# An attention-and-FFN layer on eight cores: the table-decode work is dealt anew over the stages

## The chip, the cores and the metric

The kernel runs on the eight NeuronCores of one Trainium2 chip. Each core has five engines with instruction streams of their own: TensorE (PE), VectorE (DVE), ScalarE (ACT), GpSimd (POOL) and SyncE (SP, which here only issues DMAs). They meet only at semaphores. The metric is the device time of one execution in microseconds, that of the slowest of the eight cores.

## What is computed

```python
xn = layernorm(x)                                   # x: (2, 4096, 2048) fp32
# attention, linear, 16 heads of 128
Q = relu(xn @ Wq.T + bq) * decay;  K = relu(xn @ Wk.T + bk) * decay;  V = xn @ Wv.T + bv
KV = einsum('bhnd,bhne->bhde', K, V);  Ksum = K.sum(axis=2)
Z = 1.0 / (einsum('bhnd,bhd->bhn', Q, Ksum)[..., None] + 1e-6)
attn = (einsum('bhnd,bhde->bhne', Q, KV) * Z) @ Wo.T + bo
# feed-forward, weights given as 4-bit indices into a table of 16 values
gate = xn @ lut[gate_idx].T;  up = xn @ lut[up_idx].T     # idx: (5504, 2048)
ffn = (silu(gate) * up) @ lut[down_idx].T                 # idx: (2048, 5504)
out = x + attn + ffn
```

## The kernel before

Each core takes one of the two batches and a quarter of its rows (1024 tokens, eight tiles of 128) for the output, but computes K, V and their products over all 4096 rows of its batch (32 tiles), so that no core needs another. The cores exchange nothing, and each decodes all of the three feed-forward matrices for itself.

**The units.** The three index matrices are cut into 43 chunks each (`IC = 43`) of 128 x 2048, 129 pieces in all, numbered k = 0 to 128 (`NITER`): gate and up alternate through k = 0 to 85, and down follows as k = 86 to 128 (`g_mat_ic`, line 28). I call the decoding of one piece a unit. It has a part on POOL, `g_front(gpsimd, k)` (line 136): start the load of piece k+1's indices into `gi`, cast piece k from int8 to bf16 into `gb` (line 133), and, when DVE is done, store the result `wt` to DRAM (line 162). And it has a part on DVE, `g_vec(vector, k)` (line 142): for each of the 16 table values compare and scale (lines 150 and 152) and add up in `wt` (line 155). There is one `gb` and one `wt`, so `g_vec(k)` waits for the cast of k and until the stores of all earlier pieces have landed (`s_go`), and the cast of k waits for `g_vec(k-1)`.

**The stages** are blocks of code; in each, every engine waits at the start until all engines have finished the block before. A list for each stage says which units it carries.

- Load: Wk and Wv go to SBUF as bf16.
- A, list `GA`, 32 tiles, one unit in each: DVE reduces tile t (L184), then, for tile t-1, computes the statistics and `xn` (L215), and then does its unit. ACT, in its order for iteration t: square of tile t (L188), square root and copy for t-1 (L202, L211), and for tile t-2 the copies of the transposes (L426), of K (L430) and of V (L435) out of PSUM. PE: transposes (L452), K and V projections (L462, L474), the products KV and Ksum (L483, L488). At the end DVE copies KV (L399).
- B1, `GB1`, the core's own eight tiles: layernorm and transposes, one unit a tile.
- B2, `GB2`, Q: ACT casts Wq, PE computes 32 groups of 17 matmuls into four PSUM buffers, DVE applies the relu (L663), counts `u` from 1 to 32 and does a unit after every fourth.
- B3, `GB3`, attention: eight tiles, short work on PE, ACT and DVE, then two units one behind the other.
- B5a, `GB5a`, output projection: two halves of Wo, the second loaded when PE has done the first; 16 groups into two PSUM buffers; for each, DVE does a unit and then the copy to `woacc` (L871).
- B4, `GB4`, gate and up: 43 chunks. SP loads the chunk's decoded weights into `w1sb` and `w2sb` (one buffer each) when PE is done with the chunk before; PE does 4 groups of 16 matmuls (L925, L931), ACT the silu (L946), DVE two multiplies (L958) and then a unit. PE may run at most two chunks ahead of DVE's multiplies.
- Last stage (B5b), `GB5b`, down: four passes of two tiles. In each pass SP loads all 43 chunks of the decoded down matrix (two buffers), PE does 8 matmuls for each (L1052) and adds `woacc` (L1060), and DVE adds the residual (L1003), for which SP loads `xo`. The load of a chunk waits until its unit's store has landed. DVE does the six units k = 123 to 128 first; these are the chunks 37 to 42 of down.

Of the kernel before, what the change touches and what calls it, by code (L numbers as in the profile page):

```python
# [20 lines left out]
NT = 32  # L21
OT = 8
DC = 16
IC = 43
NITER = 3 * IC
# [8 lines left out]
def build():  # L34
# [38 lines left out]
    with es0:  # L73
# [62 lines left out]
        def g_front(gpsimd, k):  # L136
            if k + 1 < NITER:
                g_dma_idx(gpsimd, k + 1)
            g_cast(gpsimd, k)
            g_out(gpsimd, k)  # L140
# [30 lines left out]
                _vi += 1  # L171
        NVEC = _vi

        GA = list(range(0, 32))
        GB1 = list(range(32, 40))
        GB2 = list(range(40, 48))
        GB3 = list(range(48, 64))
        GB5a = list(range(64, 80))
        GB4 = list(range(80, 123))
        GB5b = list(range(123, NITER))  # L180

        def ln_vec_sum(vector, x_t, pb):
            b = 16 * pb
# [178 lines left out]
        with nc.Block() as blk:  # L362
# [10 lines left out]
            @blk.vector  # L373
            def _(vector):
                bwait(vector)
                for t in range(NT + 1):
                    if t < NT:
                        vector.wait_ge(s_xp[t % 2], XA[t % 2] + 16 * (t // 2 + 1))
                        i = ln_vec_sum(vector, xt[t % 2], t % 2)
                        inc(i, "s_ve", s_ve, 1)  # L380
                        assert C["s_ve"] == vsumA(t)
                    u = t - 1
                    if 0 <= u < NT:
                        vector.wait_ge(s_sc, spreA(u))
                        i = ln_vec_stats(vector, u % 2)
                        inc(i, "s_ve", s_ve, 1)
                        vector.wait_ge(s_sc, smidA(u))
                        i = ln_vec_recip(vector, u % 2)
                        inc(i, "s_ve", s_ve, 1)
                        vector.wait_ge(s_sc, spostA(u))  # L390
                        if u > 0:
                            vector.wait_ge(s_mm, mA(u - 1, 2))
                        i = ln_vec_xn(vector, xt[u % 2], xn_bf, u % 2)
                        inc(i, "s_ve", s_ve, 1)
                        assert C["s_ve"] == vxnA(u)
                        g_vec(vector, GA[u])
                vector.wait_ge(s_mm, mA(NT - 1, 11))
                for b in range(4):
                    i = vector.tensor_copy(KV_sb[:, b * 512 : (b + 1) * 512], ps_kv[b][:])  # L399
                    inc(i, "s_ve", s_ve, 1)  # L400
                i = vector.tensor_copy(Ksum_sb[:], ps_ks[:])
                inc(i, "s_ve", s_ve, 1)
                bdone(vector)
# [90 lines left out]
            @blk.gpsimd  # L494
            def _(gpsimd):
                bwait(gpsimd)
                for t in range(NT):
                    g_front(gpsimd, GA[t])
                bdone(gpsimd)

        BB[0] += 1
# [23 lines left out]
        with nc.Block() as blk:  # L525
            @blk.sync
            def _(sync):
                bwait(sync)
                for t in range(OT):
                    if t >= 1:  # L530
                        sync.wait_ge(s_ve, vB1(t - 1, 4))
                    d = sync.dma_start(out=xtb1[0][:], in_=xo[t * 128 : (t + 1) * 128, :])
                    inc(d, "s_x0", s_xp[0], 16)
                bdone(sync)

            @blk.scalar
            def _(scalar):
                bwait(scalar)
                for t in range(OT):
                    scalar.wait_ge(s_ve, vB1(t, 1))  # L540
                    i = ln_scalar_pre(scalar, xtb1[0], t % 2)
                    inc(i, "s_sc", s_sc, 1)
                    scalar.wait_ge(s_ve, vB1(t, 2))
                    i = ln_scalar_mid(scalar, t % 2)
                    inc(i, "s_sc", s_sc, 1)
                    scalar.wait_ge(s_ve, vB1(t, 3))
                    i = ln_scalar_post(scalar, t % 2)
                    inc(i, "s_sc", s_sc, 1)
                bdone(scalar)

            @blk.vector
            def _(vector):
                bwait(vector)
                for t in range(OT):
                    vector.wait_ge(s_xp[0], XB1[0] + 16 * (t + 1))
                    i = ln_vec_sum(vector, xtb1[0], t % 2)
                    inc(i, "s_ve", s_ve, 1)
                    vector.wait_ge(s_sc, sB1(t, 1))
                    i = ln_vec_stats(vector, t % 2)
                    inc(i, "s_ve", s_ve, 1)  # L560
                    vector.wait_ge(s_sc, sB1(t, 2))
                    i = ln_vec_recip(vector, t % 2)
                    inc(i, "s_ve", s_ve, 1)
                    vector.wait_ge(s_sc, sB1(t, 3))
                    i = ln_vec_xn(vector, xtb1[0], xnb1, t % 2)
                    inc(i, "s_ve", s_ve, 1)
                    for g in range(2):
                        vector.wait_ge(s_mm, mB1(t, 1 + g))
                        dst = xnT_own[:, g * 8 : (g + 1) * 8, t * 128 : (t + 1) * 128]
                        i = vector.tensor_copy(dst, ps_trb[:].rearrange("p (a b) -> p a b", a=8))  # L570
                        inc(i, "s_ve", s_ve, 1)
                    g_vec(vector, GB1[t])
                bdone(vector)

            @blk.tensor
            def _(tensor):
                bwait(tensor)
                for t in range(OT):
                    tensor.wait_ge(s_ve, vB1(t, 4))
                    for g in range(2):  # L580
                        if g == 1:
                            tensor.wait_ge(s_ve, vB1(t, 5))
                        elif t > 0:
                            tensor.wait_ge(s_ve, vB1(t - 1, 6))
                        for kk in range(8):
                            dc = g * 8 + kk
                            i = tensor.transpose(ps_trb[:, kk * 128 : (kk + 1) * 128],  # L587
                                                 xnb1[:, dc * 128 : (dc + 1) * 128], eye_sb[:])
                        inc(i, "s_mm", s_mm, 1)
                bdone(tensor)  # L590

            @blk.gpsimd
            def _(gpsimd):
                bwait(gpsimd)
                for t in range(OT):
                    g_front(gpsimd, GB1[t])
                bdone(gpsimd)

        BB[0] += 1
# [12 lines left out]
        with nc.Block() as blk:  # L612
# [43 lines left out]
            @blk.vector  # L656
            def _(vector):
                bwait(vector)
                u = 0
                for qc in range(H):  # L660
                    for h2 in range(2):
                        vector.wait_ge(s_mm, MB2 + u + 1)
                        i = vector.tensor_scalar(Q_sb[:, qc, h2 * 512 : (h2 + 1) * 512],  # L663
                                                 ps_q[u % 4][:], 0.0, None, ALU.max)
                        inc(i, "s_ve", s_ve, 1)
                        u += 1
                        if u % 4 == 0 and (u // 4 - 1) < len(GB2):
                            g_vec(vector, GB2[u // 4 - 1])
                bdone(vector)

            @blk.gpsimd
# [28 lines left out]
        with nc.Block() as blk:  # L700
# [50 lines left out]
            def _(vector):  # L751
                bwait(vector)
                for t in range(OT):
# [4 lines left out]
                    for bb in range(4):  # L758
# [6 lines left out]
                        i = vector.drain()  # L765
                        inc(i, "s_ve", s_ve, 1)
                    for g in range(2):
# [1 line left out]
                        dst = attnOT[:, g * 8 : (g + 1) * 8, t * 128 : (t + 1) * 128]  # L769
                        i = vector.tensor_copy(dst, ps_tr3[:].rearrange("p (a b) -> p a b", a=8))  # L770
                        inc(i, "s_ve", s_ve, 1)
                    g_vec(vector, GB3[2 * t])
                    g_vec(vector, GB3[2 * t + 1])
                bdone(vector)

            @blk.gpsimd
# [24 lines left out]
        with nc.Block() as blk:  # L801
# [61 lines left out]
            @blk.vector  # L863
            def _(vector):
                bwait(vector)
                u = 0
                for hf in range(2):
                    for t in range(OT):
                        g_vec(vector, GB5a[u])
                        vector.wait_ge(s_mm, MB5a + u + 1)  # L870
                        i = vector.tensor_copy(woacc[:, t, hf * 1024 : (hf + 1) * 1024], ps_w[u % 2][:])  # L871
                        inc(i, "s_ve", s_ve, 1)
                        u += 1
                bdone(vector)
# [25 lines left out]
        with nc.Block() as blk:  # L900
# [51 lines left out]
            def _(vector):  # L952
                bwait(vector)
                for ic in range(IC):
                    for h2 in range(2):
# [4 lines left out]
                                                 ps_u[ic % 2][:, h2 * 512 : (h2 + 1) * 512],  # L960
                                                 ALU.mult)
                        inc(i, "s_ve", s_ve, 1)
                    g_vec(vector, GB4[ic])
                bdone(vector)

            @blk.gpsimd
# [21 lines left out]
        with nc.Block() as blk:  # L988
# [5 lines left out]
            @blk.vector  # L994
            def _(vector):
                bwait(vector)
                for k in GB5b:
                    g_vec(vector, k)
                for p in range(4):
                    vector.wait_ge(s_mm, MB5 + (p + 1) * (IC + 1))  # L1000
                    vector.wait_ge(s_xo, 16 * 2 * (p + 1))
# [5 lines left out]
            @blk.gpsimd  # L1007
            def _(gpsimd):
                bwait(gpsimd)
                for k in GB5b:  # L1010
                    g_front(gpsimd, k)
                for p in range(4):
                    for t2 in range(2):
                        t = 2 * p + t2
# [116 lines left out]
```

## Time and profile before

| | us |
|---|---|
| timed runs | 5612.29, 5667.51 (median 5639.9) |
| the profiled execution | 5601.4 |
| its span on the slowest core (core 1) | 5599.9 |
| spans of the eight cores | 5561.8 to 5599.9 |

| engine, core 1 | busy us | share of the span |
|---|---|---|
| DVE | 4116.8 | 74% |
| PE | 2609.0 | 47% |
| ACT | 523.0 | 9% |
| POOL | 388.6 | 7% |

The span runs from the first to the last instruction of a core. A busy share is a mean over stages that have different limits, and so it doesn't say what a change in one of them is worth. What follows is read from the order of time on single engines: the start of an instruction, its duration, and in square brackets how long its engine had been idle before it and what ended that. "Granted clock" is TensorE's clock as a share of full speed.

### The profile page before, as it was taken

The page shows a single profiled execution, that of the slowest core. Times are in us where ns is not written, and L with a number is a line of the kernel's source. Part 1 is how long each engine was busy: PE and PEld are TensorE (multiplying, and loading weights), DVE is VectorE, ACT ScalarE, POOL GpSimd, SP SyncE. Part 2 cuts the span into 40 slices and gives each one's busy share as a digit, 9 for nine tenths or more (in the row PEclk, how much of TensorE's full clock was granted, in tenths as well). Part 3 has the DMA queues.
Part 4 walks back from the last instruction along what each step waited for, and adds up shares of the span by engine and source line. Part 5 has one row for each costly group of instructions (what it writes and reads, how often), then busy time and mean ns, then how long its engine had stood idle before and what let it go on. Part 6 is the DMA issues. An engine that isn't in the chain of part 4 may idle for free. (4 is left out here: it accounts for less than half of the span.)

```text
span 5599.9 us, 35187 instructions; the slowest of 8 cores (5561.8 to 5599.9 us)
## 1 busy us (share of the span) xinstructions
PE 2609.0 (47%) x11649; PEld 1078.5 (19%) x11649; DVE 4116.8 (74%) x4515; ACT 523.0 (9%) x715; POOL 388.6 (7%) x404
## 2 busy tenths in 40 slices
PE   0589898988700055000004132654444444423666
PEld 0233333333300021000001010222211111111222
DVE  0788888878488279888867887888888888888000
ACT  4122222222100200000010100000000000000000
POOL 0000000000000000000000000000000000000000
PEclk9989999988855566555556565777777766767999
DMA  7111111111011300000021200111111111123565
GB/s 242 57 48 41 52 40 53 40 46 40 27 40 45 111 32 23 17 23 23 23 64 33 78 24 30 63 57 53 53 53 54 56 56 53 45 95 106 196 216 200
DMA packets 86257, 364.93 MB, mean 65 GB/s; under 512 B 10871, under 2 KB 10871, under 8 KB 72761
## 3 DMA queue, kind: packets, MB, share of 16 engines
q1 hardware_dynamic: 56028, 252.82, 13.3%
q0 software_dynamic: 30048, 109.86, 5.6%
q8 instruction: 94, 1.54, 0.1%
q14 instruction: 87, 0.71, 0.0%
HBM read 286.61 MB, written 76.02 MB: 65 GB/s over the span
## 5 line engine op out<-in xcount | busy, mean ns | idle before, releaser
L155 DVE TENSOR_TENSOR wt<-wt,plane 128x2048 bf16<-128x2048 bf16 x1935 | 2369.9, 1225 | 147.5 <-issue 4.3
L152 DVE TENSOR_SCALAR plane<-gb,lutb 128x2048 bf16<-128x2048 bf16 x1935 | 1444.2, 746 | 0.0
L925 PE MATMUL ps_g<-arena,w1sb 128*128 128x512 bf16 x1376 | 413.8, 468 | 750.3 <-DVE arena L958 663.3
L462 PE MATMUL ps_rot<-wk_bf,xnT_sb 128*128 128x512 bf16 x2048 | 548.8, 429 | 43.6 <-ACT xnT_sb L426 43.6
L1052 PE MATMUL ps_d<-arena 128*128 128x512 bf16 x1376 | 344.8, 397 | 349.9 <-DMA arena<-w2h 328.8
L474 PE MATMUL ps_rot<-wv_bf,xnT_sb 128*128 128x512 bf16 x2048 | 483.6, 391 | 0.0
L851 PE MATMUL ps_w<-arena 128*128 128x512 bf16 x512 | 143.8, 451 | 469.3 <-ACT arena L835 235.3
L925 PEld LDWEIGHTS ps_g<-arena,w1sb 128*128 128x128 bf16 x1376 | 155.3, 115 | 1001.5 <-issue 922.2
L931 PE MATMUL ps_u<-arena,w2sb 128*128 128x512 bf16 x1376 | 321.8, 388 | 0.0
L1003 DVE TENSOR_TENSOR xtb<-ps_d,xtb 128x2048 f32<-128x2048 f32 x8 | 18.0, 2286 | 390.0 <-DMA xtb<-xo 376.9
L462 PEld LDWEIGHTS ps_rot<-wk_bf,xnT_sb 128*128 128x128 bf16 x2048 | 209.6, 107 | 346.5 <-issue 211.3
L647 PE MATMUL ps_q<-arena 128*128 128x512 bf16 x512 | 143.3, 443 | 239.9 <-ACT arena L632 151.7
L150 DVE TENSOR_SCALAR wt<-gb,lutb 128x2048 bf16<-128x2048 bf16 x129 | 96.8, 750 | 213.2 <-DMA w2h<-wt 108.1
L133 POOL CAST gb<-gi 128x2048 bf16<-128x2048 int8 x129 | 245.4, 1902 | 0.0
L474 PEld LDWEIGHTS ps_rot<-wv_bf,xnT_sb 128*128 128x128 bf16 x2048 | 193.9, 100 | 254.9 <-issue 86.4
L719 PE MATMUL ps_o<-KV_sb,arena 128*128 128x128 bf16 x128 | 17.5, 304 | 471.2 <-DVEq L765 471.2
L1052 PEld LDWEIGHTS ps_d<-arena 128*128 128x128 bf16 x1376 | 127.3, 100 | 567.1 <-issue 454.4
L946 ACT ACTIVATE silu<-ps_g 128x512 f32<-128x512 f32 x86 | 51.3, 597 | 1359.5 <-DVE arena L958 1307.9
L931 PEld LDWEIGHTS ps_u<-arena,w2sb 128*128 128x128 bf16 x1376 | 137.1, 100 | 170.6 <-issue 35.4
L184 DVE TENSOR_REDUCE st<-xt 128x1 f32<-128x2048 f32 x32 | 73.1, 2285 | 129.3 <-DMA xt<-xb 123.7
L851 PEld LDWEIGHTS ps_w<-arena 128*128 128x128 bf16 x512 | 56.0, 112 | 556.5 <-issue 526.5
L587 PE MATMUL ps_trb<-eye_sb,arena 128*128 128x128 bf16 x128 | 16.2, 306 | 297.0 <-DVE arena L215 289.4
(84 smaller groups left out, 1362.5 us busy)
## 6 DMA issues: line engine op xcount, KB each, us to landing
arena<-w2h SPq DMA_DIRECT2D x172, 512.0 KB, 3.4
xt<-xb SPq DMA_DIRECT2D x32, 1024.0 KB, 4.8
gi<-g POOLq DMA_DIRECT2D x86, 256.0 KB, 3.8
w0h<-wt POOLq DMA_DIRECT2D x43, 512.0 KB, 3.0
w1h<-wt POOLq DMA_DIRECT2D x43, 512.0 KB, 3.0
w1sb<-w0h SPq DMA_DIRECT2D x43, 512.0 KB
w2sb<-w1h SPq DMA_DIRECT2D x43, 512.0 KB, 4.3
w2h<-wt POOLq DMA_DIRECT2D x43, 512.0 KB, 3.0
```

Source lines behind the costliest of these rows:

```text
L133: i = eng.tensor_copy(gb[:], gi[k % 2][:])
L150: vector.tensor_scalar(wt[:], gb[:], 0.0, lutb[:, 0:1], ALU.is_equal, ALU.mult)
L152: vector.tensor_scalar(planes[v % 2][:], gb[:], float(v), lutb[:, v : v + 1], ALU.is_equal, ALU.mult)
L155: vector.tensor_tensor(wt[:], wt[:], planes[v % 2][:], ALU.add)
L184: return vector.reduce_sum(st[:, b : b + 1], x_t[:], axis=AX)
L462: tensor.matmul(ps_rot[j % 2][:], xnT_sb[:, dc * 128 : (dc + 1) * 128], wk_bf[:, dc, j * 512 : (j + 1) * 512], start=(dc == 0), stop=False)
L474: tensor.matmul(ps_rot[j % 2][:], xnT_sb[:, dc * 128 : (dc + 1) * 128], wv_bf[:, dc, j * 512 : (j + 1) * 512], start=(dc == 0), stop=False)
L647: tensor.matmul(pq[:], wbig[:, dc, qc * 128 : (qc + 1) * 128], xnT_own[:, dc, h2 * 512 : (h2 + 1) * 512], start=(dc == 0), stop=False)
L851: tensor.matmul(pw[:, j2 * 512 : (j2 + 1) * 512], attnOT[:, mc, t * 128 : (t + 1) * 128], wohalf[:, mc, j2 * 512 : (j2 + 1) * 512], start= ...
L925: i = tensor.matmul(pg[:, h2 * 512 : (h2 + 1) * 512], w1sb[:, dc * 128 : (dc + 1) * 128], xnT_own[:, dc, h2 * 512 : (h2 + 1) * 512], start ...
L931: i = tensor.matmul(pu[:, h2 * 512 : (h2 + 1) * 512], w2sb[:, dc * 128 : (dc + 1) * 128], xnT_own[:, dc, h2 * 512 : (h2 + 1) * 512], start ...
L1052: i = tensor.matmul(ps_d[t2][:, j * 512 : (j + 1) * 512], hT_sl(ic, slice(t * 128, (t + 1) * 128)), w3sb[ic % 2][:, j * 512 : (j + 1) * 51 ...
```

## The change

The lists are cut anew, and each stage's loop takes its share of its list by a new helper, so that a stage may have more or fewer units than iterations: iteration i of n takes the list's elements from `len * i // n` up to `len * (i + 1) // n`. POOL's loops run over the list itself.

| stage | A | B1 | B2 | B3 | B5a | B4 | last |
|---|---|---|---|---|---|---|---|
| units before | 32 | 8 | 8 | 16 | 16 | 43 | 6 |
| units after | 38 | 8 | 12 | 14 | 18 | 39 | 0 |

```diff
-        GA = list(range(0, 32))
-        GB1 = list(range(32, 40))
-        GB2 = list(range(40, 48))
-        GB3 = list(range(48, 64))
-        GB5a = list(range(64, 80))
-        GB4 = list(range(80, 123))
-        GB5b = list(range(123, NITER))
+        GA = list(range(0, 38))
+        GB1 = list(range(38, 46))
+        GB2 = list(range(46, 58))
+        GB3 = list(range(58, 72))
+        GB5a = list(range(72, 90))
+        GB4 = list(range(90, NITER))
+        GB5b = []
+
+        def g_slice(lst, i, n):
+            return lst[len(lst) * i // n : len(lst) * (i + 1) // n]
...
-                        g_vec(vector, GA[u])
+                        for k in g_slice(GA, u, NT):
+                            g_vec(vector, k)
...
-                for t in range(NT):
-                    g_front(gpsimd, GA[t])
+                for k in GA:
+                    g_front(gpsimd, k)
...
-                    g_vec(vector, GB1[t])
+                    for k in g_slice(GB1, t, OT):
+                        g_vec(vector, k)
...
-                        if u % 4 == 0 and (u // 4 - 1) < len(GB2):
-                            g_vec(vector, GB2[u // 4 - 1])
+                        for k in g_slice(GB2, u - 1, 32):
+                            g_vec(vector, k)
...
-                    g_vec(vector, GB3[2 * t])
-                    g_vec(vector, GB3[2 * t + 1])
+                    for k in g_slice(GB3, t, OT):
+                        g_vec(vector, k)
...
-                        g_vec(vector, GB5a[u])
+                        for k in g_slice(GB5a, u, 16):
+                            g_vec(vector, k)
...
-                    g_vec(vector, GB4[ic])
+                    for k in g_slice(GB4, ic, IC):
+                        g_vec(vector, k)
...
             @blk.vector
             def _(vector):
                 bwait(vector)
-                for k in GB5b:
-                    g_vec(vector, k)
                 for p in range(4):
...
             @blk.gpsimd
             def _(gpsimd):
                 bwait(gpsimd)
-                for k in GB5b:
-                    g_front(gpsimd, k)
                 for p in range(4):
```

## Rows read from the trace of the kernel before

**Rows 1.** DVE's groups by line: xcount, busy us, mean ns, idle us before.

```profile
L150 DVE TENSOR_SCALAR wt<-gb,lutb 128x2048 bf16<-128x2048 bf16 x129 | 96.8, 750 | 213.2 <-DMA w2h<-wt 108.1 <-DMA w0h<-wt 58.1 <-DMA w1h<-wt 27.1
...
L958 DVE TENSOR_TENSOR arena<-silu,ps_u 128x512 bf16<-128x512 f32 x86 | 55.3, 684 | 36.9 <-PE ps_u L931 26.2 <-issue 10.8
```

**Rows 2.** Busy time by stage, core 1: stretch, PE, PEld, DVE, ACT, POOL, clock, DMA.

```profile
146.40:1516.40 1370.00, 1185.03 (x5888) 500.73 (x5888) 1090.85 (x1158) 305.53 (x481) 94.95 (x96) 0.90 0.13 43
...
4970.00:5202.50 232.50, 97.03 (x352) 34.70 (x352) 179.01 (x188) 0.00 (x0) 18.35 (x19) 0.76 0.40 134
5202.50:5600.00 397.50, 255.28 (x1056) 95.93 (x1056) 13.46 (x6) 0.00 (x0) 3.72 (x7) 0.96 0.60 204
```

**Rows 3.** DVE in order of time, start of A: start us, us, instruction, idle before.

```profile
156.82 0.75 DVE L150 TENSOR_SCALAR wt<-gb,lutb 128x2048 bf16<-128x2048 bf16 x1
...
187.23 2.29 DVE L184 TENSOR_REDUCE st<-xt 128x1 f32<-128x2048 f32 x1 [0.19 <-issue]
...
196.13 0.75 DVE L150 TENSOR_SCALAR wt<-gb,lutb 128x2048 bf16<-128x2048 bf16 x1
```

**Rows 4.** DVE, then ACT in order of time, a middle tile of A.

```profile
719.34 2.29 DVE L184 TENSOR_REDUCE st<-xt 128x1 f32<-128x2048 f32 x1 [0.19 <-issue]
...
723.16 1.91 ACT L188 ACTIVATE wt<-xt 128x2048 bf16<-128x2048 f32 x1
```

**Rows 5.** DVE in order of time, end of A.

```profile
1431.99 0.74 DVE L150 TENSOR_SCALAR wt<-gb,lutb 128x2048 bf16<-128x2048 bf16 x1
...
1508.66 2.48 DVE L399 CAST KV_sb<-ps_kv 128x512 bf16<-128x512 f32 x4 [46.49 <-PE ps_ks L488]
```

**Rows 6.** DVE in order of time, stage B3: units of tile 1, and tile 2's first.

```profile
2353.14 0.74 DVE L150 TENSOR_SCALAR wt<-gb,lutb 128x2048 bf16<-128x2048 bf16 x1
...
2387.07 0.75 DVE L150 TENSOR_SCALAR wt<-gb,lutb 128x2048 bf16<-128x2048 bf16 x1 [3.73 <-DMA w0h<-wt]
...
2427.42 0.74 DVE L150 TENSOR_SCALAR wt<-gb,lutb 128x2048 bf16<-128x2048 bf16 x1
```

**Rows 7.** DVE in order of time, stage B2: third copy, first and last unit.

```profile
1988.96 0.69 DVE L663 TENSOR_SCALAR arena<-ps_q 128x512 bf16<-128x512 f32 x1 [3.78 <-PE ps_q L650]
...
1993.45 0.74 DVE L150 TENSOR_SCALAR wt<-gb,lutb 128x2048 bf16<-128x2048 bf16 x1
...
2231.58 0.75 DVE L150 TENSOR_SCALAR wt<-gb,lutb 128x2048 bf16<-128x2048 bf16 x1 [1.05 <-DMA w0h<-wt]
```

**Rows 8.** DVE in order of time, stage B5a: two neighbouring units.

```profile
3002.90 0.75 DVE L150 TENSOR_SCALAR wt<-gb,lutb 128x2048 bf16<-128x2048 bf16 x1 [2.32 <-DMA w1h<-wt]
...
3036.82 0.75 DVE L150 TENSOR_SCALAR wt<-gb,lutb 128x2048 bf16<-128x2048 bf16 x1 [2.32 <-DMA w0h<-wt]
```

**Rows 9.** Stage B4 in order of time: DVE's first and last unit, then PE.

```profile
3505.48 0.75 DVE L150 TENSOR_SCALAR wt<-gb,lutb 128x2048 bf16<-128x2048 bf16 x1
...
4939.78 0.75 DVE L150 TENSOR_SCALAR wt<-gb,lutb 128x2048 bf16<-128x2048 bf16 x1 [2.19 <-DMA w2h<-wt]
...
3523.84 4.37 PE L931 MATMUL ps_u<-arena,w2sb 128*128 128x512 bf16 x16
...
4220.14 5.30 PE L925 MATMUL ps_g<-arena,w1sb 128*128 128x512 bf16 x16 [18.38 <-DVE arena L958]
...
4232.18 3.62 PE L931 MATMUL ps_u<-arena,w2sb 128*128 128x512 bf16 x16
```

**Rows 10.** Last stage in order of time: PE's start and DVE's add, passes 0 and 1.

```profile
4982.32 6.49 PE L1052 MATMUL ps_d<-arena 128*128 128x512 bf16 x16 [97.69 <-DMA arena<-w2h]
...
5197.81 2.29 DVE L1003 TENSOR_TENSOR xtb<-ps_d,xtb 128x2048 f32<-128x2048 f32 x1 [13.04 <-PE ps_d L1060]
...
5202.56 5.60 PE L1052 MATMUL ps_d<-arena 128*128 128x512 bf16 x16 [4.92 <-DVE xtb L1003]
...
5328.23 4.49 DVE L1003 TENSOR_TENSOR xtb<-ps_d,xtb 128x2048 f32<-128x2048 f32 x2 [125.93 <-DMA xtb<-xo]
```

**Rows 11.** The instructions of L399 on core 4.

```profile
L399 DVE CAST KV_sb<-ps_kv x4: 681/681/692, 1473.5 to 1475.3; 128x512 bf16<-128x512 f32 x4
```

More of the change, by code:

```diff
@@ L594, in _ @@
                 bwait(gpsimd)
-                for t in range(OT):
-                    g_front(gpsimd, GB1[t])
+                for k in GB1:
+                    g_front(gpsimd, k)
                 bdone(gpsimd)
```

## The prediction

> **What bounds the kernel now.** I read the page first. VectorE (DVE) is busy 74% of the span and TensorE (PE) 47%, and DVE's time is nearly all one pattern: 129 "units" of LUT decoding, each one `TENSOR_SCALAR` at L150 and fifteen pairs at L152 and L155 [rows 1]. Next the busy time by stage [rows 2]: PE is busy 86% of stage A (1185 of 1370 us), but in the last stage DVE is nearly idle after pass 0, and passes 1 to 3 run on DMA and PE. Then I read DVE's order of time, stage by stage, for the distance from one unit's first instruction to the next one's. That distance is the price of a unit, and the rest of the argument uses it alone.
>
> A unit keeps DVE 30.2 us: the first starts at 156.82 and the reduce behind it at 187.23, 30.41 with 0.19 of idling [rows 3]. The next unit can't start at once: it waits for the store of `wt` to land (L150's idle time names DMA `w2h<-wt` and its like [rows 1]). Where two units stand back to back, in B3, that wait is 3.73 us and the distance 33.93 us [rows 6]. In B5a a copy out of PSUM stands between two units, the wait is shorter by it (2.32 us), and the distance is again 33.9 [rows 8]. So up to 3.7 us of other DVE work between two units is free, and an added unit costs about 33.9 us wherever DVE sets the pace.
>
> Does it in stage A? A tile has one unit, the reduce of a later tile, the small statistics and `xn`. ScalarE (ACT) is in order there: its copies of tile u's transposes (L426) stand behind the square of tile u+2 (L188), which waits for DVE's reduce of u+2, which stands behind unit u. So PE can't run ahead of DVE by a tile. The first gap, with PE not yet limiting, is 196.13 - 156.82 = 39.31 us: 30.41 for the unit and 8.90 for the chain reduce, square, square root, reciprocal, transposes, `xn` [rows 3]. The mean over the 31 gaps is (1431.99 - 156.82) / 31 = 41.13 us [rows 3, 5]. In a middle tile the reduce ended at 721.63 and the square began 1.53 us later, held by the V copies, that is by PE [rows 4]. DVE and PE are level in A within 1.8 us a tile, and the slower of them at each tile is paid.
>
> **The change, stage by stage.** The units are the same 129; only their place changes: A 32 to 38, B1 8 to 8, B2 8 to 12, B3 16 to 14, B5a 16 to 18, B4 43 to 39, last stage 6 to 0. No matmul, DMA or wait is added. Each moved unit takes its index load, its POOL cast and its store with it, on POOL's queue, in the same order.
>
> Stage A, +6. `g_slice(GA, u, 32)` gives two units at u = 5, 10, 15, 21, 26 and 31. For the first five the gap becomes the PE-free gap and one distance more, 39.31 + 33.93 = 73.24, in place of 41.13: 5 x 32.1 = 160.6 us. The slack of PE is thus taken off already. PE stands idle some 33 us in each and restarts at a lower clock. Sixteen matmuls took 5.30 us after 18.4 us of idling and 6.49 us after 97.7 us, against 3.62 us in flow [rows 9, 10]; but PE already restarts in every tile of A (granted clock 0.90 over the stage [rows 2]), so only the difference between two restarts is new, 0 to 1.2 us each. I take 0.6: +3. The sixth, at u = 31, is free: after the last unit DVE waits 46.5 us for PE's last tile [rows 5], more than 33.9; 12.6 us of that cover is left, and with none it would cost 33.9. A: +163.6. Bounds: +128 if the clock of A rises (below), +177 with no slack gained (5 x 34.3 and 5 x 1.2).
>
> B1: one unit a tile as before, 0.
>
> B2, +4. Units now follow u = 3, 6, 8, 11, 14, 16, 19, 22, 24, 27, 30, 32 instead of every fourth. DVE's wait for Wq at the start isn't used, since no unit stands before u = 3. The first starts at about 1989.6 (the third copy begins at 1988.96, 0.69 us long) in place of 1993.45. Before, seven gaps span 2231.58 - 1993.45, 34.02 each [rows 7]; two or three 0.69 us copies between units stay under 3.7 us. The last of twelve starts at 1989.6 + 11 x 34.02 = 2363.8 and not at 2231.58: +132.2. Bounds +130 and +136 (four full prices).
>
> B3, -2. Tiles 0 and 4 have one unit: each loses one back-to-back distance: -67.9 [rows 6].
>
> B5a, +2, at u = 7 and 15: back to back, +67.9. The weight reload for the second half was already covered by DVE's units, so it hides nothing new; the pair at u = 15 stands behind all of PE's work and is fully paid.
>
> B4, -4. The mean gap is (4939.78 - 3505.48) / 42 = 34.15 us [rows 9]. Chunks without a unit are 0, 10, 21 and 32. At 10, 21 and 32 PE is far ahead (it finishes a chunk 16 us after DVE frees a buffer: 4220.14 to 4232.18 + 3.62 [rows 9]); the four multiplies (4 x 0.68 us [rows 1] and one short ACT step) fit into the landing wait, so the whole gap is saved. At chunk 0 it isn't: DVE goes on to chunk 1, whose weights are only then being loaded, and PE's last group for it ends at 3523.84 + 4.37 = 3528.2. The multiply ends at 3528.9 and the first unit starts there and not at 3505.48: 23.4 us given back. B4: -136.6 + 23.4 = -113.2. Bounds -137 (start hidden) and -102 (each of the other three exposes 3.7).
>
> Last stage, -6. Before, PE starts at 4982.32, overtakes the units at chunk 37, and DVE's first add is at 5197.81: 215.5 us. A pass with no units is 5202.56 to 5328.23, 125.7 us [rows 10]. Pass 0 has the same loads and matmuls, so its add comes at about 5108.0: -89.8. Here is the point of the whole sum: six units lay in this pass and cost not 6 x 33.9 = 203 us but 90, because PE and DMA did 37 chunks beneath them. Bounds -84 and -96: a pass a twentieth slower or faster, since it hangs on the landing of 43 loads.
>
> Sum: 163.6 + 0 + 132.2 - 67.9 + 67.9 - 113.2 - 89.8 = **+92.8 us**. The profiled execution took 5601.4 us (span 5599.9): 5694.2. The two timed runs are 5612.29 and 5667.51, median 5639.9. The middle of all three executions is 5612.3; I set the forecast on that: 5705.
>
> A rule speaks against taking the units out of the last stage: the Trainium skill, "Perfetto Trace Analysis", section Optimization Strategy, says that stages with different busiest engines may gain from being interleaved; the last stage is such an overlap, and the change ends it. By the rule there is a loss without a size; a reader who takes only its advice to work on the most-contended engine would write 0, as DVE's work doesn't change.
>
> **The rivals.**
> 1. *Only DVE's total counts.* The same 129 units, so 0 us: 5612. For it: the 74% share. Against: six units were half covered in the last stage [rows 10], and only one of the six in A is covered. If A also hid its other five, the sum would be 92.8 - 163.6 = -70.8, 5541, still within 2%. Chance 0.06.
> 2. *A's clock rises.* PE now idles for 33 us at five places. With the same program, stage A's last matmuls free DVE at 1508.7 on core 1 and at 1473.5 on core 4 [rows 5, 11]; core 1's granted clock in A is 0.90 [rows 2]. If the pauses gave core 1 the tiles of core 4, A is 35 us shorter: +57.6, 5670. Against: the other 26 gaps stay as dense as before. Chance 0.13. The Trainium skill, "TensorE: Matmul & The Clock Gate", section Seeing it yourself, tells of a limit that lowers a whole die's clock while three or more cores run dense matmuls, which bears on this; by that rule alone the 26 unbroken gaps would keep it.
> 3. *PE restarts more slowly after each doubled slot* (the other side: over 2% slower). A group of 16 costs 6.49 - 3.62 = 2.9 us more at the lower clock. Two more such groups at each of five places: +29, sum +121.8, 5734. It decides from 3.9 us a place, where the sum passes 112 us. For it: DVE no longer covers PE in those tiles. Against: the restart after 97.7 us of idling was over within one or two groups [rows 10]. Chance 0.15.
>
> **How the numbers follow.** The sum as worked out, +75 to +112 around +92.8, has 0.58, and its own range is 5680 to 5725; 0.08 is left for things with no place here, most of it longer. The 80% range takes in rival 2 and most of rival 3, and the 28 us by which the median of the two timed runs lies above my base: 5665 to 5765. A measurement of this kernel tells about 2% from no change, 112 us. Slower by over 2%: rival 3 (0.15), half of the rest (0.05), and 0.06 from the upper edge of the main case and the spread of the runs: 0.26. Faster by over 2%: even the best case gives 1.3%, so 0.02. Within 2%: 0.72.
>
> **What would show it.** In the trace after: five gaps of about 73 us between a tile's first unit and the next tile's in A, and DVE's wait before L399's successor down from 46.5 to about 12.6 us; the stretch from L663's first to its last copy 132 us longer; B3's span 68 shorter and B5a's 68 longer; the first unit of B4 about 25 us after the first chunk's multiply and not 0.6; the first pass about 126 us from PE's start to DVE's add. It would be wrong most likely in A, if gaps next to the doubled ones are not near 41 us, and then in chunk 0 of B4.

## The result: 1.4% slower, and the profile after

| | before | after |
|---|---|---|
| timed executions, median | 5631.1 us (10) | 5668.2 us (11) |
| lowest | 5572.9 us | 5654.5 us |
| profiled execution | 5601.4 us | 5672.1 us |
| ratio after / before | | 1.0138, 95% interval 1.0088 to 1.0187 |

The ratio leaves out the executions in which the cores of one die fell behind the other's at a lower granted clock or that took over 1.5% longer than the fastest: the six that stay of before have a mean of 5597.1 us and the ten of after one of 5674.2 us, while the medians in the table are of all. So the kernel became 77 us slower, with an interval of 49 to 105 us; the forecast was 92.8 us more and 5705 us. Single executions of one kernel differ by up to 3% (the kernel before, run again beside experiments 5 to 8, took 5574.8 to 5767.3 us), and in the profiles most of that arises in stage A on some of the cores (below), so the experiments are read by stage as well as by their ratio.

Stage lengths between single events are steadier than whole times. The table takes each stage from one event of DVE to the next (the KV copy, the first relu of B2, the first reciprocal of B3, the first copy of B5a, first and last multiply of B4, the first and the last residual add), as the median of the eight cores in the profiled execution; for A, of the cores whose A lies within 12 us of the shortest. Pass 0 here begins with B4's last multiply, so it holds the unit that follows that multiply; in experiments 3, 6 and 8 the last chunk has no unit, and B4 and pass 0 are read together.

| us | A | B1, Wq load | B2 | B3, Wo load | B5a | B4 | pass 0 | passes 1 to 3 |
|---|---|---|---|---|---|---|---|---|
| before | 1474.9 | 470.5 | 288.4 | 695.6 | 528.8 | 1439.5 | 262.3 | 397.4 |
| after | 1641.1 | 470.1 | 420.0 | 627.3 | 597.5 | 1325.0 | 169.1 | 397.9 |
| difference | +166.2 | -0.4 | +131.6 | -68.3 | +68.7 | -114.5 | -93.2 | +0.5 |
| forecast | +163.6 | 0 | +132.2 | -67.9 | +67.9 | -113.2 | -89.8 | 0 |

The differences add to +90.6 us.

A tile of A with two units (a doubled tile) in the trace after (DVE in order of time, core 3; start us, us, instruction, idle before), to be held against [rows 3, 6]:

```profile
827.01 1.35 DVE L218 TENSOR_SCALAR xn_bf<-xt,st 128x2048 bf16<-128x2048 f32 x1 [2.05 <-PE ps_tr L456]
828.27 0.75 DVE L150 TENSOR_SCALAR wt<-gb,lutb 128x2048 bf16<-128x2048 bf16 x1
...
862.19 0.75 DVE L150 TENSOR_SCALAR wt<-gb,lutb 128x2048 bf16<-128x2048 bf16 x1 [3.73 <-DMA w1h<-wt]
...
901.48 0.75 DVE L150 TENSOR_SCALAR wt<-gb,lutb 128x2048 bf16<-128x2048 bf16 x1
```

The second unit waits 3.73 us for the store, and the tile's gap is 901.48 - 828.27 = 73.21 us; 73.24 was forecast. The other four are 73.2 to 73.6. The pair in the last tile and what DVE waits for behind it, against [rows 5]:

```profile
1569.78 0.75 DVE L150 TENSOR_SCALAR wt<-gb,lutb 128x2048 bf16<-128x2048 bf16 x1
...
1603.71 0.75 DVE L150 TENSOR_SCALAR wt<-gb,lutb 128x2048 bf16<-128x2048 bf16 x1 [3.73 <-DMA w0h<-wt]
...
1643.12 2.48 DVE L403 CAST KV_sb<-ps_kv 128x512 bf16<-128x512 f32 x4 [9.21 <-PE ps_ks L492]
```

The wait fell from 46.5 to 9.2 us: the sixth unit is free. That it is 9.2 and not the 12.6 that were forecast is in part the choice of core: on core 4 of before, where the clock was not lowered, DVE waited 44.6 us and not 46.5. B2 after: DVE's idling before the first relu, and the first units, against [rows 7]:

```profile
2115.51 0.69 DVE L668 TENSOR_SCALAR arena<-ps_q 128x512 bf16<-128x512 f32 x1 [128.09 <-PE ps_q L655]
2119.38 0.69 DVE L668 TENSOR_SCALAR arena<-ps_q 128x512 bf16<-128x512 f32 x1 [3.18 <-PE ps_q L655]
2123.26 0.69 DVE L668 TENSOR_SCALAR arena<-ps_q 128x512 bf16<-128x512 f32 x1 [3.18 <-PE ps_q L655]
...
2154.27 1.89 DVE L668 TENSOR_SCALAR arena<-ps_q 128x512 bf16<-128x512 f32 x3 [0.19 <-issue]
```

The first of the twelve units follows the third of these rows, and the 128 us of waiting before them are left unused. The start of B4, against [rows 9]:

```profile
3767.51 0.69 DVE L964 TENSOR_TENSOR arena<-silu,ps_u 128x512 bf16<-128x512 f32 x1 [6.22 <-PE ps_u L937]
3781.69 0.69 DVE L964 TENSOR_TENSOR arena<-silu,ps_u 128x512 bf16<-128x512 f32 x1 [13.49 <-PE ps_u L937]
3788.59 0.69 DVE L964 TENSOR_TENSOR arena<-silu,ps_u 128x512 bf16<-128x512 f32 x1 [6.22 <-PE ps_u L937]
3789.20 0.75 DVE L150 TENSOR_SCALAR wt<-gb,lutb 128x2048 bf16<-128x2048 bf16 x1
```

The two multiplies of chunk 0 start at 3760.60 and 3767.51. The first unit starts 21.1 us after it could have (3767.51 + 0.6). And pass 0 of the last stage, against [rows 10]: PE's start and DVE's add are 127.3 us apart, where they were 215.5 on core 1.

```profile
5134.12 5.85 PE L1055 MATMUL ps_d<-arena 128*128 128x512 bf16 x16 [96.31 <-DMA arena<-w2h]
...
5261.40 4.49 DVE L1008 TENSOR_TENSOR xtb<-ps_d,xtb 128x2048 f32<-128x2048 f32 x2 [138.61 <-DMA xtb<-xo]
```

### The profile page after: what moved, and what is told of

Same layout as the page of the kernel before. It is cut to its first block and busy times, and to the rows that moved or that the text cites. A ratio compares the mean times of both kernels' runs of the same rounds, so it can differ in the third digit from the quotient of the medians.

```text
span 5670.5 us, 35187 instructions; the slowest of 8 cores (5647.6 to 5670.5 us)
## 1 busy us (share of the span) xinstructions
PE 2542.4 (45%) x11649; PEld 1067.4 (19%) x11649; DVE 4117.1 (73%) x4515; ACT 523.6 (9%) x715; POOL 388.5 (7%) x404
## 5 line engine op out<-in xcount | busy, mean ns | idle before, releaser
L931 PE MATMUL ps_g<-arena,w1sb 128*128 128x512 bf16 x1376 | 398.1, 455 | 701.0 <-DVE arena L964 538.9
L466 PE MATMUL ps_rot<-wk_bf,xnT_sb 128*128 128x512 bf16 x2048 | 534.3, 421 | 43.7 <-ACT xnT_sb L430 43.7
L478 PE MATMUL ps_rot<-wv_bf,xnT_sb 128*128 128x512 bf16 x2048 | 464.2, 380 | 0.0
L456 PE MATMUL ps_tr<-eye_sb,xn_bf 128*128 128x128 bf16 x512 | 43.3, 233 | 399.7 <-ACT xnT_sb L430 264.2
L724 PE MATMUL ps_o<-KV_sb,arena 128*128 128x128 bf16 x128 | 17.5, 304 | 402.7 <-DVEq L770 402.7
```

The lines of the kernel that those rows point to most:

```text
L466: tensor.matmul(ps_rot[j % 2][:], xnT_sb[:, dc * 128 : (dc + 1) * 128], wk_bf[:, dc, j * 512 : (j + 1) * 512], start=(dc == 0), stop=False)
L478: tensor.matmul(ps_rot[j % 2][:], xnT_sb[:, dc * 128 : (dc + 1) * 128], wv_bf[:, dc, j * 512 : (j + 1) * 512], start=(dc == 0), stop=False)
L931: i = tensor.matmul(pg[:, h2 * 512 : (h2 + 1) * 512], w1sb[:, dc * 128 : (dc + 1) * 128], xnT_own[:, dc, h2 * 512 : (h2 + 1) * 512], start ...
```

## The experiments

The theory, called the distance theory below: a unit costs its distance, 33.9 us, wherever DVE would not have waited, and nothing where it would. The main rival: only DVE's total counts, so any dealing of the same 129 units gives the same time. Stage lengths below are medians as in the table above.

**1. The six units back in the last stage, stage A as before.** All other lists as after the change.

```diff
-        GA = list(range(0, 38))
+        GA = list(range(0, 32))
...
-        GB5b = []
+        GB5b = list(range(123, NITER))
```

> The changed kernel with the six units k = 123 to 128 put back in the last stage and taken out of stage A (A 32, B1 8, B2 12, B3 14, B5a 18, B4 39, last 6). Distance theory (a unit costs 33.9 us where DVE would not have waited, and nothing where it would): against the changed kernel A gives back five doubled tiles, 5 x 33 = 166 us, and the first pass grows by 90 us again, so -76 us; against the kernel before it is +16 us (B2 +131, B3 -70, B5a +68, B4 -113). Rival 'only DVE's total counts': 0 against both. Rival 'the pauses in A raise its clock': without the doubled tiles some cores show gaps of 42 to 44 us in A again, and A ends near 1505 us there and not near 1475.

Ratio to before 1.002, interval 0.991 to 1.013; its two lowest executions are 5596.0 and 5596.8 us, the lowest of before beside it 5582.4: +14 where +16 was expected. A is 1477.6 us, 163.5 us less than after the change, and pass 0 is 263.2 us, 94.1 more. On cores 0 and 1, A ended at 1560.7 and 1555.8 us; the third theory expected 1505 there, but see experiment 4 on what it is worth. Most of the loss of the change, then, is this pair, five units paid in A for an overlap given up in pass 0: 163.5 - 94.1 = 69 us of the 91. The other lists together cost the rest, +17.5 us by the table, because B2 pays in full for its four units what B3 and B4 give back.

**2. One unit from the last stage to the last tile of A.**

```diff
-        GA = list(range(0, 32))
+        GA = list(range(0, 33))
...
-        GB5b = list(range(123, NITER))
+        GB5b = list(range(124, NITER))
```

> The kernel before with one unit moved from the last stage to the last tile of A (A 33, last 5, all else as before). Distance theory: A doesn't grow, since DVE's wait before the KV copies (46.5 us) falls to 12.6 us; the first pass is set by five units and no longer by six, 33.9 us less: -34 us, -0.6%. Rival 'only DVE's total counts': 0. A third case, that the last tile of A isn't free because PE's last tile hangs on DVE like the others: A +33, sum 0, with the wait before the KV copies unchanged.

Ratio 0.9935, interval 0.9825 to 1.0044, which by itself doesn't exclude that nothing changed; the lowest executions are 5546.9 and 5582.4 us, -35.5. By stage it is plain: pass 0 is 228.1 us in place of 262.3, -34.2, and A is 1478.7, now the median of all eight cores, in place of 1474.9. A third case, that the last tile isn't free, would have had A 33 us longer and is out. DVE at the end of A, core 3:

```profile
1405.57 0.75 DVE L150 TENSOR_SCALAR wt<-gb,lutb 128x2048 bf16<-128x2048 bf16 x1
...
1439.50 0.75 DVE L150 TENSOR_SCALAR wt<-gb,lutb 128x2048 bf16<-128x2048 bf16 x1 [3.73 <-DMA w1h<-wt]
...
1480.43 2.48 DVE L403 CAST KV_sb<-ps_kv 128x512 bf16<-128x512 f32 x4 [10.73 <-PE ps_ks L492]
```

Of the wait before the KV copies, 44.6 us on core 4 of before, 10.7 us are left.

**3. Four units from B4 to the last stage.**

```diff
-        GB4 = list(range(80, 123))
-        GB5b = list(range(123, NITER))
+        GB4 = list(range(80, 119))
+        GB5b = list(range(119, NITER))
+        def g_up(lst, i, n):
+            return lst[-(-len(lst) * i // n) : -(-len(lst) * (i + 1) // n)]
...
-                    for k in g_slice(GB4, ic, IC):
+                    for k in g_up(GB4, ic, IC):
```

> The kernel before with four units moved from B4 to the last stage (B4 39, last 10; chunk 0 of B4 keeps its unit). Distance theory: B4 gives 4 x 34.15 = 137 us, and the first pass, which DVE's units set as soon as they take longer than a pass without them (126 us, some 3.7 units), grows by 4 x 33.9 = 136 us: 0 us, within 8. Rival 'the last stage covers a fixed share of each unit': six units cost 90 us there in place of 203.6, 56% were covered; ten would cost 150, so -76 us, -1.4%.

B4 and pass 0 together are 1699.6 us, before 1701.1: -1.5, where 0 and -76 stood against each other. The lowest executions are 5580.0 and 5582.4 us; these runs give no ratio with an interval, so the reading rests on the stages. The overlap in pass 0 is thus worth about the same 110 us with ten units as with six (6 x 33.9 - 93.2), and more units there neither gain nor lose against B4. That is some 17 us less than the 127.3 us of the pass without units. How the 17 us arise wasn't measured; the loads of the last chunks must wait for the last units' stores, and so must the matmuls on them.

**4. The 32 units of A dealt unevenly.** Five tiles with two, five with none; all other lists as before.

```diff
+        n_at = [2 if u in (5, 10, 15, 21, 26) else 0 if u in (8, 13, 18, 24, 29) else 1
+                for u in range(NT)]
+        A_AT = [GA[sum(n_at[:u]) : sum(n_at[: u + 1])] for u in range(NT)]
...
-                        for k in g_slice(GA, u, NT):
+                        for k in A_AT[u]:
```

> The kernel before with the 32 units of A dealt unevenly: tiles 5, 10, 15, 21 and 26 do two, tiles 8, 13, 18, 24 and 29 none, all else as before. Distance theory with DVE and PE level in A: each doubled tile costs a gap of 73.2 in place of 40 to 41 us, and a tile without a unit gives back almost nothing, since PE's own way through a tile takes about 39 to 40 us: +150 to +168 us. If PE's own way were only the 36 us of its busy time a tile: the empty tiles give back 4 to 5 us each, +140 us. Rival 'only DVE's total counts' (PE runs ahead and catches up): 0 us.

Ratio 1.0295, interval 1.0166 to 1.0425; the lowest executions are 5745.7 and 5582.4 us: +163. The first reading is right and the rival with PE running ahead is out. A is 1642.7 us on cores 2 to 5, as long as with 38 units (1641.1): five tiles without a unit gave back nothing. DVE on core 2, tile 8 (no unit) and tile 9:

```profile
508.11 1.34 DVE L222 TENSOR_SCALAR xn_bf<-xt,st 128x2048 bf16<-128x2048 f32 x1 [2.05 <-PE ps_tr L460]
...
546.58 0.17 DVE L214 RECIPROCAL st<-st 128x1 f32<-128x1 f32 x1 [28.70 <-ACT st L209]
548.80 1.35 DVE L222 TENSOR_SCALAR xn_bf<-xt,st 128x2048 bf16<-128x2048 f32 x1 [2.06 <-PE ps_tr L460]
550.06 0.75 DVE L150 TENSOR_SCALAR wt<-gb,lutb 128x2048 bf16<-128x2048 bf16 x1
```

From `xn` to `xn` it is 40.7 us with no unit between, and DVE waits 28.7 us of them for ACT. ACT's square root (L209) stands behind its copies of V, and these follow PE (the last starts at 543.45 us), which is busy 35.8 us between 508 and 549 us and waits for ACT's copies in most of the rest. So 40.7 us is PE's own way through a tile, though its busy time alone comes to 36. Both ways through a tile are full, and a unit too many in one tile is paid in full.

This kernel also speaks on the clock in A. Busy time in two stretches on core 7, where A ended at 1737.9 us, and on core 2, where it ended at 1638.1 (columns as in [rows 2]):

```profile
350.00:550.00 200.00, 149.44 (x793) 65.14 (x791) 139.73 (x148) 41.02 (x65) 14.84 (x15) 0.85 0.12 41
950.00:1150.00 200.00, 179.79 (x824) 73.18 (x823) 115.84 (x125) 43.84 (x70) 8.90 (x9) 0.79 0.11 39
```

```profile
350.00:550.00 200.00, 143.18 (x769) 63.52 (x778) 136.64 (x146) 41.99 (x67) 11.89 (x12) 0.85 0.11 37
950.00:1150.00 200.00, 162.85 (x852) 71.49 (x863) 140.54 (x150) 41.71 (x66) 11.88 (x12) 0.91 0.11 37
```

In the first stretch the granted clock is the same, 0.85; in the later one core 7 has 0.79 against 0.91, PE does fewer matmuls (824 against 852) in more busy time, and DVE is busy 115.8 us and not 140.5. The kernel has five doubled tiles in A at the places of the changed kernel's first five, so these pauses of PE don't keep the clock up.

**5. B2's units moved ahead of the wait.** The changed kernel; four of its twelve units before the first relu.

```diff
+                for k in GB2[:4]:
+                    g_vec(vector, k)
...
-                        for k in g_slice(GB2, u - 1, 32):
+                        for k in g_slice(GB2[4:], u - 1, 32):
```

> The changed kernel with the same twelve units in B2, but four of them before DVE's first wait for Q (while Wq is loaded) and eight after every fourth copy. Distance theory: DVE's 127 us of idling holds four units; the stage is 4 x 33.9 less about 4 us shorter: -128 to -132 us against the changed kernel, so about -50 us against the kernel before. Rival 'only DVE's total counts': 0 against the changed kernel. Rival 'contention': the units' casts and stores slow the sixteen loads of Wq (6.9 us each) by 2 us apiece: 32 us given back.

Ratio to before 0.9919, interval 0.9846 to 0.9991: the same counts as after the change, and now 0.8% faster than before; the lowest executions are 5541.4 and 5574.8 us, -33 where about -50 was expected. From the KV copy to the end of B2 it is 771.0 us, after the change 890.5: -119.5, 9 to 13 us short of the forecast. DVE on core 1:

```profile
1991.97 0.76 DVE L150 TENSOR_SCALAR wt<-gb,lutb 128x2048 bf16<-128x2048 bf16 x1 [7.64 <-POOL gb L133]
...
2029.61 0.76 DVE L150 TENSOR_SCALAR wt<-gb,lutb 128x2048 bf16<-128x2048 bf16 x1 [7.41 <-DMA w0h<-wt]
...
2064.66 0.75 DVE L150 TENSOR_SCALAR wt<-gb,lutb 128x2048 bf16<-128x2048 bf16 x1 [4.85 <-DMA w1h<-wt]
...
2100.30 0.75 DVE L150 TENSOR_SCALAR wt<-gb,lutb 128x2048 bf16<-128x2048 bf16 x1 [5.40 <-DMA w0h<-wt]
...
2130.69 2.48 DVE L670 TENSOR_SCALAR arena<-ps_q 128x512 bf16<-128x512 f32 x4 [0.19 <-issue]
```

The waits for the store are 7.4, 4.9 and 5.4 us here and not 3.73: 6.5 us in all. The loads of Wq are under way meanwhile, and ACT's wait for each stayed at about 5 us but for three of 5.6 to 6.6 us; after the change, with no unit beside them, two of the sixteen were 5.9 and 6.1 us (core 1). The rival of 2 us on each load is out. That the stores wait for the loads fits the longer waits, but nothing else was varied to show it.

**6. The empty chunks of B4 moved away from chunk 0.** The changed kernel with `g_up` of experiment 3 in B4.

> The changed kernel with the four chunks of B4 that have no unit placed elsewhere (10, 21, 32 and the last in place of 0, 10, 21, 32). Distance theory: the 23.4 us that were lost at chunk 0, where the first unit waited for PE's second chunk, come back: -23 us against the changed kernel (0.4%), with the first unit 0.6 us after the multiply of chunk 0. Rival 'only DVE's total counts': 0.

Ratio 1.0177, interval 1.0051 to 1.0303, too wide for this size, and its lowest execution is 5650.1 us against 5654.5: the whole time doesn't show the gain. By stage B4 and pass 0 take 1472.6 us and not 1494.9, -22.3, the median span of the eight cores is 16 us shorter in the profile (5638 against 5654 us), and the first unit stands 0.6 us behind the multiply (core 4):

```profile
3766.00 0.69 DVE L967 TENSOR_TENSOR arena<-silu,ps_u 128x512 bf16<-128x512 f32 x1 [6.22 <-PE ps_u L940]
3766.60 0.75 DVE L150 TENSOR_SCALAR wt<-gb,lutb 128x2048 bf16<-128x2048 bf16 x1
```

**7. B5a's extra units moved ahead of its wait.** The changed kernel.

```diff
-                        for k in g_slice(GB5a, u, 16):
+                        for k in (GB5a[0:3] if u == 0 else GB5a[u + 2 : u + 3]):
```

> The changed kernel with the same eighteen units in B5a, but three of them before the first copy and one before each of the others. DVE idles 62 to 66 us there after its first unit, until Wo's first half is loaded. Distance theory: two more units fit but for 2 to 4 us: -64 us against the changed kernel. Rival 'only DVE's total counts': 0.

Ratio to before 1.0053, interval 0.9999 to 1.0107, with the changed kernel at 1.0138. B3 and B5a together are 1166.0 us in place of 1224.7: -58.7. That is 5 us less than forecast. The lowest executions are 5607.9 us here and 5574.8 for the kernel before.

**8. All units where DVE waits anyway.** Experiments 2, 5, 6 and 7 in one, with the last stage as before.

```diff
+        GA = list(range(0, 33))
+        GB1 = list(range(33, 41))
+        GB2 = list(range(41, 53))
+        GB3 = list(range(53, 69))
+        GB5a = list(range(69, 87))
+        GB4 = list(range(87, 123))
+        GB5b = list(range(123, NITER))
...
```

The loops are those of experiments 5 (B2), 7 (B5a) and 6 (`g_up` in B4).

> Units moved to where DVE waits anyway: A 33 (the second one in the last tile), B1 8, B2 12 (four before the first wait), B3 16, B5a 18 (three before the first copy), B4 36 (chunk 0 keeps its unit), last 6. Distance theory: seven units are taken from B4 at 34.15 us each, -239 us, and what they cost in their new places is 0 in A, 4 in B2 and 4 in B5a: -231 us against the kernel before, ratio 0.959. Rival 'only DVE's total counts': 0. Rival 'contention in the loads of Wq and Wo': 30 to 50 us less gain, ratio 0.966.

Ratio to before 0.9584, interval 0.9535 to 0.9632, executions of 5354.4 to 5362.0 us: 4.2% faster than before and 5.5% faster than the changed kernel (0.9584 / 1.0138). DVE's busy time is that of before, 4118.5 us against 4116.8; only its place differs. By stage, B4 and pass 0 are 240.8 us shorter; the seven units cost 3.4 us in A, 8.7 in B2 and 11.1 in B5a, some 15 us more than forecast. The stages add to -218 us, and the lowest executions differ by 220 us (5354.4 and 5574.8), where -231 was forecast. The ratio meets its 0.959 in part by luck: its base holds executions of before up to 5651.3 us, in which some cores took up to 70 us longer than the rest, and in none of the four here does a core stand out so. The wait in B5a before the first copy is full of units now (DVE, core 3):

```profile
2855.99 0.75 DVE L150 TENSOR_SCALAR wt<-gb,lutb 128x2048 bf16<-128x2048 bf16 x1 [8.30 <-POOL gb L133]
...
2891.59 0.75 DVE L150 TENSOR_SCALAR wt<-gb,lutb 128x2048 bf16<-128x2048 bf16 x1 [5.36 <-DMA w1h<-wt]
...
2925.56 0.75 DVE L150 TENSOR_SCALAR wt<-gb,lutb 128x2048 bf16<-128x2048 bf16 x1 [3.73 <-DMA w0h<-wt]
...
2955.95 1.23 DVE L882 CAST arena<-ps_w 128x1024 bf16<-128x1024 f32 x1 [0.19 <-issue]
```

## Why the prediction was right

- **The price of a unit**, 33.9 us wherever DVE sets the pace and nothing where it waits anyway: shown by each stage after, where the terms are met within 4 us, and by experiments 2, 5, 6, 7 and 8, which move units and nothing else. Where units were put into a wait beside large loads, they cost 5 to 13 us more than forecast (experiments 5, 7 and 8).
- **Stage A.** That a sixth tile pair is free is shown by experiment 2, and the 73.2 us of a doubled tile by the trace. That the size was met within 3 us is partly luck, since two mistakes work against each other. I took the mean gap of core 1, 41.13 us, in which tiles at a lowered clock are mixed. Core 4 of before has 1242.76 / 31 = 40.1 us between its first and its last unit of A:

```profile
155.85 0.75 DVE L150 TENSOR_SCALAR wt<-gb,lutb 128x2048 bf16<-128x2048 bf16 x1
...
1398.61 0.75 DVE L150 TENSOR_SCALAR wt<-gb,lutb 128x2048 bf16<-128x2048 bf16 x1
```

  The 26 other gaps of after average (1569.78 - 159.22 - 5 x 73.4) / 26 = 40.1 us as well. So each doubled tile cost 1 us more than I had it, 5 us in all, and the 3 us that I added for slow restarts did not come (rival 3 below). On cores without a lowered clock, five doubled tiles cost 5 x 33.3 = 166 us, as measured. But core 1 of before had its own A at 1508.7 us, and between the two slowest cores A grew by only 134.4 us. That is the main reason why the two profiled executions differ by 71 and not by 91 us; the slowest core of after also took 8.0 us longer in passes 1 to 3. The step to mend is the base: when the cores of one profile differ within a stage, the price of an edit there is to be read on the undisturbed ones, and the difference between cores is a matter of its own.
- **Rival 2, a clock that rises**, came true in its number (its A was 35 us shorter than mine, and between the slowest cores it is 29 us; its time was 5670 us) and not in its cause. The gaps of 40.1 us between the pauses are those of core 4 before, not shorter. Experiments 2 and 8, without a doubled tile before the last, have an A of 1474 to 1483 us on all eight cores; experiment 4, with the pauses, has 1738 on one. What lowers the clock on some cores in some executions stays open. The rule of the Trainium skill named in the prediction ("TensorE: Matmul & The Clock Gate", section Seeing it yourself) would have the clock fall with dense matmuls on a whole die; no run here varied how many cores work. The traces don't agree that the whole die falls together: all eight cores of A lie within 13 us of each other in six of the ten profiles, and in experiment 3 two cores of one die are at 0.83 in a stretch in which the other two are at 0.93.
- **Rival 3, a slow restart of PE**: out. Restarts behind doubled tiles cost less than the 0.6 us I gave, since the gaps after them (39.5 to 40.1 us on core 3) are no longer than the others.
- **Rival 1, only the total counts**: out, by experiment 8 above all.
- **B2, B3, B5a**: met within 1 us.
- **B4.** Chunk 0 gave back 21.1 us and not 23.4, since PE was faster in chunk 1: three of its four groups took 3.62 us on core 3, and on core 1 of before 4.37 [rows 9], 2.3 us in all. That core, at its lowered clock, was the wrong base here too. Experiment 6 shows the term apart. Chunks 10, 21 and 32 give back their whole gap, as forecast: -4 x 34.15 + 21.1 = -115.5, measured -114.5.
- **Pass 0**: -93.2 against -89.8, and experiment 1 shows it apart (+94.1). The interleaving rule of the Trainium skill ("Perfetto Trace Analysis", section Optimization Strategy) agrees in sign. Experiment 3 adds what it doesn't say: the overlap has a fixed worth, about 110 us, and isn't a share of each unit.
- **The time.** 5668.2 lies 37 us under the 5705 forecast. Of this, 16 us are the measured 77 against 92.8, within the interval of the ratio; the other 21 us are the base: 5612.3 was the middle of the three executions I had, and the result less its 77 us stands on 5591. So the time lies only 3 us inside the 80% range (5665 to 5765) and below the main case's own 5680 to 5725, next to the number of a rival that was false; that it lies inside at all is luck as much as merit. The mechanism is borne out by the stages and the experiments, and not by this number.

## What to carry to other kernels

When filler work is dealt over stages, price one piece by the distance between the starts of two neighbours, and look in each stage for where its engine waits: there a piece is free up to the length of the wait, and elsewhere it costs the whole distance, whatever the engine's busy share. The order within a stage can count more than the number: twelve units in B2 were 132 us dearer than eight when dealt evenly, and 11 us dearer with four of them ahead of the wait. And a last stage that looks idle on the filler's engine can hold an overlap worth keeping, here 110 us.

## What the runs showed of the hardware

- Stage A, in which PE was busy 86% of the time on core 1 [rows 2], ended over 100 us later on some cores than on others in the same execution (experiment 3: 1476.2 us on core 3 and 1584.1 on core 0). The late cores came in pairs, 0 and 1 or 6 and 7, in the four profiles that show it, and the granted clock went with them. What chooses them stays open. Experiment 3, the same stretches on core 0 and then on core 2 of the same die (columns as in [rows 2]):

```profile
500.00:900.00 400.00, 363.23 (x1680) 148.29 (x1678) 314.69 (x333) 86.07 (x136) 26.74 (x27) 0.83 0.12 42
900.00:1200.00 300.00, 271.95 (x1260) 111.17 (x1260) 230.86 (x244) 65.90 (x104) 20.80 (x21) 0.82 0.12 44
```

```profile
500.00:900.00 400.00, 351.00 (x1808) 153.52 (x1836) 338.31 (x359) 94.61 (x150) 29.71 (x30) 0.93 0.13 47
900.00:1200.00 300.00, 264.36 (x1373) 116.13 (x1393) 254.46 (x268) 71.47 (x114) 23.77 (x24) 0.93 0.13 46
```

- DVE waited 3.73 us for the store of a unit's 512 KB where two units stood back to back in A and B3, and up to 7.41 us while the 1 MB loads of Wq ran one behind another (experiment 5).
